# A graph network's merged stage: another order of the steps, and one addition moved from TensorE to VectorE

**Profile.** How to read it: one execution, slowest core, us unless ns; L and a number is a source line. 1 busy time by engine, 2 the same in 40 slices (tenths; PEclk the granted TensorE clock), 3 DMA queues, 4 the chain that set the end, 5 groups by cost and what they waited for, 6 DMA issues and landing times.

```text
span 1996.6 us, 26714 instructions
## 1 busy us (share of the span) xinstructions
PE 1328.1 (67%) x7940; PEld 1014.8 (51%) x7940; DVE 1280.7 (64%) x4634; ACT 867.3 (43%) x1849; POOL 1394.7 (70%) x1215
## 2 busy tenths in 40 slices
PE   4666565555556555658998998988988988970000
PEld 2444443334334433437777777777777777760000
DVE  5777783343433343448777777778777777765997
ACT  1111111111112111126656656656666566564998
POOL 7777706777777777757777777877777777744442
PEclk9778886777877777779999999999999999995555
DMA  8999988777777777646656666666666666634775
GB/s 238 293 290 287 292 247 201 196 190 184 197 185 186 190 200 192 158 146 163 149 145 159 150 148 157 148 151 162 142 153 160 133 163 159 134 85 145 236 240 175
DMA packets 322964, 365.79 MB, mean 183 GB/s; under 512 B 159531, under 2 KB 252163, under 8 KB 322821
## 3 DMA queue, kind: packets, MB, share of 16 engines
q1 hardware_dynamic: 256965, 276.91, 46.1%
q0 software_dynamic: 65856, 87.18, 24.3%
HBM read 236.59 MB, written 146.56 MB: 192 GB/s over the span
## 4 chain that ended last, share of the span: by engine, by line
DVE 32%; PE 17%; issue 4%; ACT 2%; DMA 1%; POOL 1%; DVEq 0%; SPq 0%; ACTq 0%; POOLq 0%
DVE arena L806 8%; PE bank L1102 8%; DVE arena L920 3%; PE bank L1048 3%; DVE arena L834 3%; PE bank L1051 2%; PE bank L1062 2%; PE bank L1058 2%; DVE arena L880 2%; DVE arena L904 2%; DVE arena L837 1%; DVE arena L907 1%; DVE arena L829 1%; DVE kept_x L837 1%; DVE kept_c L849 1%
## 5 line engine op out<-in xcount | busy, mean ns | idle before, releaser
L474 POOL DMA_INDIRECT arena<-m_table,ptr x392 | 432.0, 1102 | 121.3 <-issue 117.3
L546 POOL DMA_INDIRECT sum_table<-arena,put_sum x196 | 310.3, 1583 | 97.9 <-issue 56.2
L518 POOL DMA_INDIRECT node_table<-arena x196 | 201.6, 1029 | 71.6 <-issue 57.3
L474 POOL DMA_INDIRECT arena<-node_table,dst_t x196 | 188.8, 963 | 85.2 <-issue 49.3
L773 DVE TENSOR_TENSOR arena<-bank,arena 96x512 f32<-96x512 f32 x49 | 33.6, 687 | 334.2 <-ACT arena L583 334.2
L1011 PE MATMUL bank<-ident,arena 128*96 128x128 f32 x392 | 85.3, 388 | 229.0 <-DMA arena<-m_table,ptr 228.8
L474 POOL DMA_INDIRECT kept_x<-x,arena x196 | 189.6, 967 | 59.9 <-issue 59.4
L583 ACT ACTIVATE arena<-bank 96x512 f32<-96x512 f32 x49 | 29.0, 592 | 434.0 <-PE bank L1011 434.0
L602 ACT ACTIVATE arena<-bank 96x512 f32<-96x512 f32 (+1 forms) x294 | 152.9, 537 | 145.6 <-PE bank L1051 78.9
L1011 PEld LDWEIGHTS bank<-ident,arena 128*96 128x96 f32 x392 | 70.8, 242 | 270.6 <-DMA arena<-m_table,ptr 268.5
L829 DVE TENSOR_TENSOR arena<-bank,arena 96x512 f32<-96x512 f32 x147 | 99.6, 677 | 165.8 <-ACT arena L602 165.8
(11 more groups left out here) (137 smaller groups left out, 3133.9 us busy)
## 6 DMA issues: line engine op xcount, KB each, us to landing
arena<-node_table SPq DMA_DIRECT2D x98, 576.0 KB, 4.9
node_table<-arena SPq DMA_DIRECT2D x49, 768.0 KB
arena<-src_line SPq DMA_DIRECT2D x98, 256.0 KB, 4.1
sum_table<-arena SPq DMA_DIRECT2D x51, 400.0 KB, 6.7
arena<-sum_table SPq DMA_DIRECT2D x48, 400.0 KB, 3.8
arena<-cut_line SPq DMA_DIRECT2D x98, 192.0 KB, 4.4
arena<-x_columns SPq DMA_DIRECT2D x98, 192.0 KB, 3.7
node_table<-x SPq DMA_DIRECT2D x48, 384.0 KB, 6.1
```

The costliest lines, as they stand in the source:

```text
L474: return pool.indirect_dma_start(out=into, out_offset=None, in_=table, in_offset=bass.IndirectOffsetOnAxis(ap=idx, axis=0)).then_inc(done, 16)
L518: pool.indirect_dma_start(out=node_table, in_=m12[:, b % 3, j, :], in_offset=None, out_offset=bass.IndirectOffsetOnAxis(ap=put_agg[:, t:t ...
L546: pool.indirect_dma_start(out=sum_table, in_=sums[:, b % 2, j, :], in_offset=None, out_offset=bass.IndirectOffsetOnAxis(ap=put_sum[:, t:t ...
```

**Old kernel.**

- time, median of 3 runs: 1,991.14 us (1,986.64 to 1,996.87)
- the profiled execution: 1,998.35 us
- its span: 1,996.6 us
- busy: TensorE / its weight loads: 67% / 51%
- busy: VectorE / ScalarE / GpSimd: 64% / 43% / 70%
- HBM traffic: 192 GB/s over the span
- first stage, second stage, merged stage, last stage: about 0 to 345, 345 to 869, 869 to 1,808, 1,808 to 1,997 us

**Task.**

```python
def _egnn_conv(x, src, dst, edge_attr, W_msg, W_edge, W_root, b):
    msg = x[src] @ W_msg + edge_attr @ W_edge
    agg = jax.ops.segment_max(msg, dst, num_segments=x.shape[0])
    agg = jnp.where(jnp.isneginf(agg), 0.0, agg)
    return agg + x @ W_root + b
c1 = leaky_relu(_egnn_conv(x,  src, dst, edge_attr, W1_msg, W1_edge, W1_root, b1))
c2 = leaky_relu(_egnn_conv(c1, src, dst, edge_attr, W2_msg, W2_edge, W2_root, b2))
x1 = _layernorm(x + c2)
q, k, v = x1[src] @ qW, x1[dst] @ kW, x1[dst] @ vW          # 4 heads of 24
exp_s = exp(clip(sum(q * k, per head), -10, 10))
w = exp_s / (segment_sum(exp_s, src)[src] + 1e-08)
out = _layernorm(x1 + x1 + segment_sum(w * v, src))
```

**Modification.**

`second` no longer starts its accumulation with a matmul that adds layer 2's maximum through the identity. VectorE adds it from PSUM into the fetched row, applies the leaky slope in one pass (`scalar_tensor_tensor`), and adds x; ScalarE's `slope_c2` is gone. The steps are in another order: the attention of group s-1 is done wholly in step s, its put is issued two steps after its fetch where it was three, and the node units start two steps later, so that there are 51 steps with compute and two at the end that have nodes only. The `dst` rows have two buffers of their own and the nodes three. The lines of source indices and of cuts, which are broadcast to the partitions, are stored as 16-bit values by the kernel and read as such in all three stages. The diff, cut to its core; for VectorE's and TensorE's loops over the steps only the new side is shown, and ScalarE's loop is reordered alike:

```diff
-    RAW = 5
+    RAW_NODES = 3
+    LAG = 2
...
-    cut_line = nc.dram_tensor("cut_line", (EP,), F32, kind="Internal").ap()
+    cut_line = nc.dram_tensor("cut_line", (EP,), BF16, kind="Internal").ap()
+    src_line = nc.dram_tensor("src_line", (EP,), U16, kind="Internal").ap()
...
-        cut = carve(2, GE)
-        src_row = carve(2, GE, dt=I32)
+        cut = carve(2, GE, dt=BF16)
+        src_row = carve(2, GE, dt=U16)
...
+        units, k_node, k_ends = [], {}, {}
+        for s in range(G + LAG):
+            if s >= LAG:
+                k_node[2 * (s - LAG)] = len(units)
+                units.append(("nodes", 2 * (s - LAG)))
+            if s < G:
+                k_ends[s] = len(units)
+                units.append(("ends", s))
+            if s >= LAG:
+                k_node[2 * (s - LAG) + 1] = len(units)
+                units.append(("nodes", 2 * (s - LAG) + 1))
+
+        def nodes_of(s):
+
+            return 2 * (s - LAG) if LAG <= s < G + LAG else None
+
+        def raw_of(k):
+            kind, i = units[k]
+            return raw_nodes[i % RAW_NODES] if kind == "nodes" else raw_ends[i % 2]
...
+            sp.dma_start(src_line.rearrange("(p t) -> p t", t=TILES), src_row[:, 0, 0:TILES]).then_inc(cut_stored, 16)
...
-            for g in range(G + 1):
-                if g < G:
-                    for k, n in ((3 * g, 2 * g), (3 * g + 2, 2 * g + 1)):
-                        wait(sp, u_root_done, k - 1)
-                        sp.dma_start(unit_xT[0:D, k % 2, :], x_columns[:, n * GE:(n + 1) * GE]).then_inc(n_xT_in[n % 2], 16)
-                        wait(sp, u_pre_made, k - RAW + 1)
-                        sp.dma_start(raw[k % RAW], unit_rows(node_table, n)).then_inc(n_raw_in[n % 4], 16)
-                b = g - 1
-                if b >= 0:
+            for s in range(G + LAG):
+                b = s - 1
+                if 0 <= b < G:
                     wait(sp, e_same_made, b)
                     sp.dma_start(att_row[:, :], src_line[b * GE:(b + 1) * GE][None, :].to_broadcast([P, GE])
                                  ).then_inc(e_row_in, 16)
+                n1 = nodes_of(s)
+                if n1 is not None:
+                    for n in (n1, n1 + 1):
+                        k = k_node[n]
+                        wait(sp, u_root_done, k - 1)
+                        sp.dma_start(unit_xT[0:D, k % 2, :], x_columns[:, n * GE:(n + 1) * GE]).then_inc(n_xT_in[n % 2], 16)
+                        if n >= RAW_NODES:
+                            wait(sp, u_pre_made, k_node[n - RAW_NODES] + 1)
+                        sp.dma_start(raw_of(k), unit_rows(node_table, n)).then_inc(n_raw_in[n % 4], 16)
...
-            for g in range(G + 3):
-                if g < G:
-                    wait(pool, e_src_added, g - 1)
-                    for j in range(TG):
-                        t = g * TG + j
-                        fetch(m2_got[:, g % 2, j, :], m2_table, ptr[:, t:t + 1], e_m2_got[g % 2])
-                    k = 3 * g + 1
-                    wait(pool, u_pre_made, k - RAW + 1)
-                    for j in range(TG):
-                        t = g * TG + j
-                        fetch(raw[k % RAW][:, j, :], node_table[0:N, :], dst_t[:, t:t + 1], e_dst_got[g % 2])
-                b = g - 3
+            for s in range(G + 2):
+                if s < G:
+                    if s >= 2:
+                        wait(pool, u_pre_made, k_ends[s - 2] + 1)
+                    for j in range(TG):
+                        t = s * TG + j
+                        fetch(raw_ends[s % 2][:, j, :], node_table[0:N, :], dst_t[:, t:t + 1], e_dst_got[s % 2])
+                    wait(pool, e_src_added, s - 1)
+                    for j in range(TG):
+                        t = s * TG + j
+                        fetch(m2_got[:, s % 2, j, :], m2_table, ptr[:, t:t + 1], e_m2_got[s % 2])
+                b = s - 2
...
-            def slope_c2(k):
-                wait(act, u_c2_done, k + 1)
-                slope(raw[k % RAW][:, :, 0:D], bank[2 + k % 2][:, 0:TG * D].rearrange("p (r d) -> p r d", d=D), u_c2_sloped)
...
             def unit_sum(k, into):
-                c2 = raw[k % RAW][:, :, 0:D]
-                wait(dve, u_c2_sloped, k + 1)
+                c2 = raw_of(k)[:, :, D:2 * D]
+                wait(dve, u_c2_done, k + 1)
                 nc.vector.tensor_tensor(c2, bank[2 + k % 2][:, 0:TG * D].rearrange("p (r d) -> p r d", d=D), c2,
-                                        ALU.max).then_inc(u_c2_made, 1)
+                                        ALU.add).then_inc(u_c2_made, 1)
                 dve.wait_ge(u_c2_made, k + 1)
-                nc.vector.tensor_tensor(into, raw[k % RAW][:, :, 2 * D:NODE], c2, ALU.add).then_inc(u_pre_made, 1)
+                nc.vector.scalar_tensor_tensor(c2, c2, SLOPE, c2, ALU.mult, ALU.max).then_inc(u_c2_sloped, 1)
+                dve.wait_ge(u_c2_sloped, k + 1)
+                nc.vector.tensor_tensor(into, raw_of(k)[:, :, 2 * D:NODE], c2, ALU.add).then_inc(u_pre_made, 1)
...
+            for s in range(G + LAG + 2):
+                w, t, b, n1, n2_before = s % 2, s - 1, s - 1, nodes_of(s), nodes_of(s - 1)
+                if 0 <= t <= G + LAG:
+                    v = t % 2
+                    wait(dve, l_std_made, t + 1)
+                    wait(dve, l_x1_made, t - LAG - 1)
+                    dve.wait_ge(l_rstd_made, t + 1)
+                if n1 is not None:
+                    leaky_c1(k_node[n1])
+                if n2_before is not None:
+                    n = n2_before + 1
+                    wait(dve, e_srcT_done, n // 2 + 1)
+                    unit_sum(k_node[n], x1_of(n))
+                    dve.wait_ge(u_pre_made, k_node[n] + 1)
+                    if s == G + LAG:
+                if s < G:
+                    leaky_c1(k_ends[s])
+                    rows, c2 = group_x(s), group_c(s)
+                    wait(dve, *turn(e_m2_got, s, PUT))
+                    nc.vector.tensor_tensor(c2, c2, m2_got[:, w], ALU.add).then_inc(e_src_added, 1)
+                    dve.wait_ge(e_src_added, s + 1)
+                    nc.vector.scalar_tensor_tensor(c2, c2, SLOPE, c2, ALU.mult, ALU.max).then_inc(e_src_leaky, 1)
+                    dve.wait_ge(e_src_leaky, s + 1)
+                    nc.vector.tensor_tensor(rows, rows, c2, ALU.add).then_inc(e_src_made, 1)
+                if 0 <= b < G:
+                    v = b % 2
+                    dve.wait_ge(e_row_in, 16 * (b + 1))
+                    wait(dve, e_joined, b)
+                    for j in range(TG):
+                        col, at, width = b * TG + j, j * (j + 1) // 2 * P, (j + 1) * P
+                        compared = nc.vector.tensor_scalar(same[:, at:at + width], att_row[:, 0:width],
+                                                           src_f[:, col:col + 1], None, ALU.is_equal)
+                    compared.then_inc(e_same_made, 1)
+                    wait(dve, e_q_copied, b + 1)
+                    wait(dve, e_kv_done, b + 1)
+                    for h in range(2):
+                        rows = q_sb[:, 2 * h:2 * h + 2, :]
+                        made = nc.vector.tensor_tensor(rows, rows, key_value(h)[:, :, 0:D], ALU.mult)
+                    made.then_inc(e_prod_made, 1)
+                    dve.wait_ge(e_prod_made, b + 1)
+                    nc.vector.tensor_reduce(scores[:].rearrange("p j h -> p (j h)"),
+                                            q_sb[:].rearrange("p j (h d) -> p (j h) d", d=DH), AX.X,
+                                            ALU.add).then_inc(e_score_made, 1)
+                    dve.wait_ge(e_score_made, b + 1)
+                    nc.vector.tensor_tensor(scores[:], scores[:], both_rstd[:, v, :, None].to_broadcast([P, TG, HEADS]),
+                                            ALU.mult).then_inc(e_scaled_made, 1)
+                    dve.wait_ge(e_scaled_made, b + 1)
+                    wait(dve, e_exp_made, b)
+                    nc.vector.tensor_scalar(clipped[:], scores[:], -CLIP, CLIP, ALU.max, ALU.min).then_inc(e_clip_made, 1)
+                if s < G:
+                    dve.wait_ge(e_src_made, s + 1)
+                    measure(group_x(s), moments[:, w], 3 * TG, TG)
+                if n1 is not None:
+                    unit_sum(k_node[n1], x1_of(n1))
+                    dve.wait_ge(u_pre_made, k_node[n1] + 1)
+                    measured = measure(x1_of(n1), moments[:, w], TG, TG)
+                    if s >= G:
+                        measured.then_inc(l_measured, 1)
+                if 0 <= b < G:
+                    wait(dve, e_exp_made, b + 1)
+                                            rstd[:, b % 2, 2 * TG:3 * TG, None].to_broadcast([P, TG, HEADS]),
+                    dve.wait_ge(e_weight_made, b + 1)
+                if n1 is not None:
+                    leaky_c1(k_node[n1 + 1])
+                if s < G:
+                    wait(dve, e_dstT_done, s)
+                    unit_sum(k_ends[s], dst_pre)
```

(160 more changed lines are left out.)

134 lines of the change are left out of this document (11 added, 123 removed).

**Predicted.** The prediction had the first stage bound by DMA, the second paced by GpSimd's gathers, and merged steps floored by GpSimd's transfers at 18.1 us: 1,991 - 12 - 20 + 2 - 4 = 1,957 us, range 1,930 to 1,989.

**Effect.** Change in run time: +2.6%.

The changed kernel took 2,043.94 us (median of 4 runs, 2,040.42 to 2,050.97) against 1,994.01 us before in the same comparison: ratio 1.026, 95% interval 1.0234 to 1.0286. It is slower by 2.6%; 1,957 us and a gain were forecast.

What follows compares the result with a forecast made beforehand.

Steps and rivals of the forecast that it cites:

- the term of 20 us saved in the merged stage: Merged stage: a step was to fall from 18.7 to 18.3 us, 0.4 x 49 = 20 us.
- the 18.1 us of GpSimd's twelve transfers: Merged stage: twelve indirect transfers and 12 issue gaps a step, so the step can't come under 18.1 us.
- the score chain inside one step: Merged stage: product, sum, exponent, weighting and join in one step, but a shorter wait for puts; 18.3 us expected.
- TensorE's saved 2.9 us a step: Merged stage: identity additions cost 2 x 487 ns for each of three units; saving worth at most 0.6 us a step.
- The prediction's strongest way to a loss: Merged stage: clock falls towards 0.79, a 19.4 us compute chain paces the step; 2,010 us; slower by over 0.5%: 0.10.
- VectorE's load: Merged stage: three more passes, 1.7 us a step on top of 299 of 400 us, stay under the period.
- The first stage: DMA-bound stage: 2-byte lines read 9.5 MB less, 36 us at 262 GB/s, counted as 12 us saved.
- The discount for shorter packets: First stage: shorter packets are less efficient, so 12 us were counted instead of 36.
- The two microseconds given back for the longer tail: End of the merged stage: two extra steps of node units run while the last puts are issued; 2 us lost.
- The 4 us that 16-bit compares and broadcasts were to give elsewhere: Elsewhere in the kernel: compares and broadcasts in 2 bytes were to save 4 us.

**Why the prediction was wrong.**

**The main cause.** With its instructions unchanged and only extra matmuls in TensorE's wait before the join, the changed kernel fell from 2,043.94 to 1,930.83 us. What made the change slower is that TensorE's clock halves behind that wait. In the changed kernel TensorE stands 3.3 to 3.4 us in each step before the join, the matmul group that adds up equal sources, until VectorE has weighted the values; after it the granted clock is 0.50 for about 6.6 us; the join takes 4.59 instead of 2.48 us, the transpose behind it 1.06 instead of 0.64, the next matmul group 1.64 instead of 1.02. That is 3.15 us, on a path on which these groups lie in series with VectorE's. The step took 20.48 us, and 18.19 us with the wait filled, 2.3 us less. The rest of the 3.15 does not show, since GpSimd, whose transfers take 18.1 us a step, then sets the pace: between 920 us and the stage's end it waited 17.5 us in all for the joined sums with the wait filled, and 110.9 us in the changed kernel.

**What of the change made the wait.** Both halves. In the new order, moving the addition took two pairs of matmuls of 0.81 us out of what TensorE does while VectorE works towards the values, and put two leaky passes of 0.57 us into that work, in place of one of 0.5 us on ScalarE. Moved to VectorE alone, in the old order, it cost 75 us (2,065.56 against 1,990.63 us); with the waits filled the same kernel took 1,965.45 us, 25 less than the kernel before. The new order puts scores, exponent, values and join into one step, with the sum and statistics of a node unit between the scores and the values: with the addition back on TensorE the wait before the join was still 1.6 to 1.9 us where it had been 1.0, the step 19.6 us where it had been 18.7, and the merged stage 998 us where it had been 957. The two losses do not add: 41 us for the order and 70 for the addition, 79 for both. With the waits filled and the clock at 1.00 the two orders are equal to 2 us in 930, at GpSimd's pace: neither the order nor the three extra passes of VectorE lifted the step above it. What they would cost against the kernel before with its own waits filled is not shown, since that was not run.

**The step of the prediction that failed.** It is the term of 20 us saved in the merged stage, where 79 were lost. The prediction took the 18.1 us of GpSimd's twelve transfers as the floor of a step and wrote "so I expect 18.3 us"; the step took 20.48. The floor was right: 18.19 and about 18.15 us were measured where the clock held. But the same sentence names the score chain inside one step, and no time was worked out for it beyond the 0.2 us. The new program order would have shown the risk: between the scores and the values VectorE has four statistics, a node sum of three passes and four more statistics, and TensorE, two pairs of matmuls shorter, runs out of released work in the meantime. In the changed kernel VectorE was busy 3.06 of 3.20 us in which TensorE stood. The prediction counted TensorE's saved 2.9 us a step as a saving and not as idle time in front of a dependent group. The 2.9 us were also too many: they are six matmuls at 487 ns, but the two of a pair overlap, so that a pair took 0.81 us and the next group began 0.65 us after it, which makes 1.9 to 2.4 us for three.

**The clock.** The kernel before already showed the mechanism in its timeline: behind the same 0.99 us wait its join took 2.48 us in some steps and 4.56 in others. I used 0.95 as an average and did not ask which steps made it less than one. Those with a slow join, 13 of 45, took 19.4 or 21.2 us and the others 17.8 to 18.1. Had all been fast, GpSimd's 18.1 us would have set the step instead of 18.7, an estimate of some 28 us over 49 steps that the old kernel was already paying for its waits; the kernel before with its waits filled was not run. The prediction's strongest way to a loss, a lower clock and a longer compute chain, had the right mechanism and too small a size: clock 0.79 and a step of 19.4 us for 2,010 us, where the clock was 0.83 and the step 20.48; a 0.50 that always falls on the join costs more than the mean tells.

By its page TensorE: Matmul & The Clock Gate (Part 1), the Trainium skill has the array throttled to half clock by default, with activity releasing it to the full clock. The windows here agree: 0.50 behind the wait, 1.00 once matmuls have run again, 1.00 without a break where the wait was filled.

**VectorE's load.** The prediction had it under the period in spite of three more passes, and that was right: VectorE was busy 307 of 400 us after, 299 before, and 346 in the fastest kernel, the changed one with the wait filled. VectorE as a whole was never the limit. What mattered was where its passes stood: with the node sum moved behind the values, the same work took 1,973.51 us.

**The first stage.** I had 9.5 MB fewer at 262 GB/s as 36 us and then cut that to 12 for shorter packets. The 262 GB/s came from a window that ended 41 us behind the stage; the stage itself moved 290, which makes 33 us. Measured were 31 us by the border of the first stage (299.0 to 268.1 us with the 16-bit lines alone), and 28 us in the time of the whole kernel (1,962.83 against 1,991.04). The rate hardly suffered: 290 GB/s before, 286 with the 16-bit lines. The discount for shorter packets was the mis-sized term.

**The small terms.** The two microseconds given back for the longer tail were right: from GpSimd's last gather to the last stage's first multiply it was 59 us before and 61 after. The 4 us that 16-bit compares and broadcasts were to give elsewhere did not come. The comparisons' median is 402 ns with 32-bit and 400 ns with 16-bit indices, and the second stage had 145 gathers of one kind in 400 us both with the 32-bit and with the 16-bit lines.

The net, in the profiled executions: 33 us less ahead, 79 more in the merged stage, 46 in all.

**What to carry to other kernels.**

When work is taken off an engine that is busy nine tenths of the time, follow its program order to the next instruction that waits for another engine: the work removed from in front of it becomes idle time there, and on TensorE the idle time can halve the clock of the groups that follow. Read the same matmul's duration over several steps before the change; two durations at a factor of nearly two mean that the stage sits at the edge, and that a longer wait in the wrong place will cost more than itself. The repair is to shorten the chain that ends the wait, by moving other work behind it, or, as a test, to fill the wait with matmuls that nobody reads.

**What the runs showed of the hardware that was not expected.**

Matmuls that do nothing useful made a kernel 5.5% faster: 1,930.83 against 2,043.94 us, at 2.4 us of them in each step of 18.2. The changed kernel so filled is also 3.0% faster than the kernel before (0.9701); about half of that, 28 of 60 us, is what the 16-bit lines bring by themselves.

A wait of 3.3 us in an otherwise busy step was followed by half clock in each of 41 steps. A wait of 1.0 us, with another of up to 1.0 us some 2 us before it, was followed by a slow join (4.1 to 4.6 us instead of 2.48) in 13 of 45 steps, with the same work around it; two waits of about 1.4 and 1.5 us within 5 us were followed by one of over 4 us in 27 of 42. The length of the wait alone does not decide it: behind waits of 1.0 to 1.2 us in the changed kernel with its wait filled all 46 joins took 2.48 us, and so did those behind waits of 0.3 to 0.9 us in the kernel with the values before the node sum. Why one step of the kernel before ran its join at 0.50 and its neighbour at 1.00 was not settled.

Broadcast reads of 1 KB rows moved at nearly the rate of those of 2 KB in the DMA-bound stage: 286 against 290 GB/s at a DMA share of 1.00 and 1.03.
